# Earlier loads in the dense passes of a two-layer graph transformer: K and V ahead of queries, weights fetched during the last edge group

### What does this kernel compute?

```python
# N = 3125 nodes, D = 256, 8 heads of 32, 100000 edges plus one self edge per node, 2 layers
h = layernorm(x) @ w_in + b_in
for l in range(2):
    xn = layernorm(h, ln1_g[l], ln1_b[l])
    q, k, v = xn @ wq[l] + bq[l], xn @ wk[l] + bk[l], xn @ wv[l] + bv[l]
    scores = einsum("ehd,ehd->eh", q[dst], k[src]) / sqrt(32)
    attn = softmax of scores over the edges of each dst        # segment max, exp, segment sum
    agg = segment_sum(attn * v[src], dst)
    h = h + agg @ wo[l] + bo[l]                                # after terms that cancel
    xn2 = layernorm(h, ln2_g[l], ln2_b[l])
    h = h + gelu(xn2 @ w1[l] + b1[l]) @ w2[l] + b2[l]
x = x + h
y = layernorm(x)
out = x + layernorm(y + mixture of the 2 experts (of 8) chosen by a router)
```

### What was edited?

- Dense weights (`w_up`, `w_down`, `w_qkv`, `w_sq`, biases) move to the end of `ring`, into the slots that the last edge group of 4 blocks doesn't use; they are loaded in SyncE's queue ahead of that group's stores (`next_weights`), no longer after the edge stage.
- `V`, `h` and `homes` of batch it+2 are requested inside batch it (`next_vh`, `next_homes`), as soon as their buffers are free, no longer at the start of batch it+1.
- The last batch of `mid` computes and stores all K and V before its queries. GpSimd's first gathers of layer 1 then wait for K, V and `h` alone; the second block waits for the end of the pass, the fourth for the stored queries. ScalarE stages the gather indices before that end.
- The batch loops (`batches`, `pairs`) are unrolled in Python in place of loops on the engines. Their callers drop the engine argument; these lines are left out below.

```diff
@@ -244,12 +244,19 @@
         h_b = part(BT * D, TN).rearrange("p (j c) -> p j c", j=BT)
         tok = part(BT * D, TN).rearrange("p (j c) -> p j c", j=BT)
         tok_T = part(2 * BT * TN).rearrange("p (a n) -> p a n", a=2)
+        kv_b = part(BT * ROW, TN).rearrange("p (j c) -> p j c", j=BT)
+        at_tokens = o
+        o = RING - (2 * FFN + FFN // P * D + 2 * 3 * D + 2 * D + 3 * D + 2 * D)
+        assert o >= (SLOTS - LASTG) * QD * ROW
+        w_up = part(2 * FFN).rearrange("p (a n) -> p a n", a=2)
+        w_down = part(FFN // P * D).rearrange("p (f n) -> p f n", f=FFN // P)
+        at_weights = o
         w_qkv = part(2 * 3 * D).rearrange("p (a n) -> p a n", a=2)
         w_sq = part(2 * D).rearrange("p (a n) -> p a n", a=2)
-        kv_b = part(BT * ROW, TN).rearrange("p (j c) -> p j c", j=BT)
         row_qkv = part(3 * D, TN)
         bias_sq, bias_down = part(D, TN), part(D, TN)
-        at_tokens = o
+        assert o == RING
+        o = at_tokens
         qf = part(BT * QC, TN).rearrange("p (j c) -> p j c", j=BT)
         qr = part(BT * QC, TN).rearrange("p (j c) -> p j c", j=BT)
         h_second = part(BT * D, TN).rearrange("p (j c) -> p j c", j=BT)
...
@@ -376,18 +381,21 @@
         t_sum = kv_b.rearrange("p j c -> p (j c)")[:, BT * D:BT * D + NBATCH * D].rearrange("p (b c) -> p b c", b=NBATCH)
         MLP_CUT = ((0, 3 * TN), (3 * TN, 2 * TN))
 
-        def batches(eng, one):
-
-            with eng.Fori(0, NBATCH - 1) as it:
-                one(it, False)
-            one(NBATCH - 1, True)
-
-        def pairs(eng, one):
-
-            with eng.Fori(0, NBATCH // 2) as i:
-                one(i * 2, False, 0)
-                one(i * 2 + 1, False, 1)
-            one(NBATCH - 1, True, 0)
+        def batches(one):
+
+            for it in range(NBATCH):
+                one(it, it == NBATCH - 1)
+
+        def pairs(one):
+
+            for it in range(NBATCH):
+                one(it, it == NBATCH - 1, it % 2)
+
+        def late_kv(j):
+            return bank[4 + j % 4][0:TN, :]
+
+        def late_q(j):
+            return bank[(2, 3, 0, 1, 5)[j]][0:TN, 0:D]
 
         def q_bank(third, i):
...
@@ -541,17 +549,20 @@
                     sp.dma_start(own_v[:, :, :], rows(kv_in, it, D, ROW)).then_inc(s["x_in"], 16)
                     sp.dma_start(h_n[kind][:, :, :], rows(h_dram, it)).then_inc(s["x_in"], 16)
 
+                def next_vh(it):
+                    if it < NBATCH:
+                        sp.wait_ge(s["tok"], o.turn1(it - 1) + 1)
+                        load_vh(it)
+
                 def batch(it, last, p):
 
                     if last and kind == "mid":
                         for x in range(2):
                             positions(x, x, G)
-                    if not last:
-                        hold(sp, s["tok"], o.turn1(it) + 1, S["sp_passed"])
-                        load_vh(it + 1)
-                        if kind == "last":
-                            hold(sp, s["stat"], o.norm1(it) * BT + BT, S["sp_passed"])
-                            load_x(it + 1)
+                    if kind == "last" and not last:
+                        sp.wait_ge(s["stat"], o.norm1(it) * BT + BT)
+                        load_x(it + 1)
+                        next_vh(it + 2)
                     hold(sp, s["done"], it + 1, S["sp_passed"])
                     sp.dma_start(rows(h_dram, it), h_of[p]).then_inc(S["h_out"], 16)
                     if kind == "mid":
@@ -559,6 +570,8 @@
                             hold(sp, s["kvc"], it * BT + j + 1, S["sp_passed"])
                             sp.dma_start(kv_out.rearrange("(t p) c -> p t c", p=TN)[:, bass.ds(it * BT + j, 1), :],
                                          kv_b[:, j:j + 1, :]).then_inc(S["kv_out"], 16)
+                            if j == 2:
+                                next_vh(it + 2)
                         hold(sp, s["q_done"], it + 1, S["sp_passed"])
                         sp.dma_start(rows(q_tab[0:N, :], it), qf).then_inc(S["q_out"], 16)
                     hold(sp, S["h_out"], it * 16 + (no * NBATCH + 1) * 16, s["out_free"])
@@ -570,7 +583,8 @@
                 load_vh(0)
                 if kind == "last":
                     load_x(0)
-                pairs(sp, batch)
+                next_vh(1)
+                pairs(batch)
                 if kind == "mid":
                     q_tiles(NBATCH * 4, QT - NBATCH * 4)
 
@@ -604,6 +618,8 @@
                         positions(k + 2, par, blocks_of(k + 2))
                     if not first:
                         put(k - 1, 1)
+                    if nn == LASTG:
+                        next_weights()
                     if nn:
                         put(k, 0)
                     else:
@@ -611,6 +627,9 @@
                             put_pair(k, i)
 
                 in_groups(step)
+
+            def next_weights():
+                load_w("mid", 0)
 
             sp.sem_inc(S["agg_out1"], 16)
             load_w("in", 0)
@@ -636,17 +655,19 @@
 
             sp.wait_ge(S["edges_over"], 1)
             firsts(0)
-            load_w("mid", 0)
             staggered("mid")
             kv_in = kv_table2
+
+            def next_weights():
+                load_w("last", 1)
+                sp.dma_start(w_qkv[:, 0, 0:2 * NEXP].rearrange("p (a n) -> p a n", a=2), A["L0_ffn_Wr"].rearrange("(a p) n -> p a n", p=P)).then_inc(S["gate_in"], 16)
+                sp.dma_start(row_qkv[0:1, 0:NEXP], A["L0_ffn_br"].rearrange("(a n) -> a n", a=1)).then_inc(S["gate_in"], 16)
+                sp.dma_start(row_qkv[0:1, D:2 * D], A["L0_ffn_gamma"].rearrange("(a n) -> a n", a=1)).then_inc(S["gate_in"], 16)
+                sp.dma_start(row_qkv[0:1, 2 * D:3 * D], A["L0_ffn_beta"].rearrange("(a n) -> a n", a=1)).then_inc(S["gate_in"], 16)
+
             edges(1)
             sp.wait_ge(S["edges_over"], 2)
             firsts(1)
-            load_w("last", 1)
-            sp.dma_start(w_qkv[:, 0, 0:2 * NEXP].rearrange("p (a n) -> p a n", a=2), A["L0_ffn_Wr"].rearrange("(a p) n -> p a n", p=P)).then_inc(S["gate_in"], 16)
-            sp.dma_start(row_qkv[0:1, 0:NEXP], A["L0_ffn_br"].rearrange("(a n) -> a n", a=1)).then_inc(S["gate_in"], 16)
-            sp.dma_start(row_qkv[0:1, D:2 * D], A["L0_ffn_gamma"].rearrange("(a n) -> a n", a=1)).then_inc(S["gate_in"], 16)
-            sp.dma_start(row_qkv[0:1, 2 * D:3 * D], A["L0_ffn_beta"].rearrange("(a n) -> a n", a=1)).then_inc(S["gate_in"], 16)
             staggered("last")
 
...
@@ -742,19 +763,24 @@
                     hold(pool, s["rs_step"], no + 1, S["pool_passed"])
                     gps.tensor_tensor(rs[:, :], rs[:, :], half[0:TN, :], ALU.pow).then_inc(s["rs_ready"], 1)
 
+                def next_homes(it):
+                    if it < NBATCH:
+                        pool.wait_ge(s["tok"], o.turn1(it - 1) + 1)
+                        homes(it)
+
                 def batch(it, last, p):
-                    if not last:
-                        hold(pool, s["tok"], o.turn1(it) + 1, S["pool_passed"])
-                        homes(it + 1)
                     if kind == "last" and not last:
                         root(o.norm1(it))
+                        next_homes(it + 2)
                     root(o.norm2(it, last))
                     if kind == "mid" and not last:
                         root(o.norm1(it))
+                        next_homes(it + 2)
 
                 homes(0)
                 root(0)
-                pairs(pool, batch)
+                next_homes(1)
+                pairs(batch)
 
             def gathers(layer):
                 def group(k, par, n, begin):
@@ -763,6 +789,10 @@
                         if begin and layer == 0 and par == 0 and i == 1:
                             pool.wait_ge(PS["in"]["q_cp"], NT)
                             pool.wait_ge(S["q_out"], NT * 16)
+                        if begin and layer and par == 0 and i == 1:
+                            pool.wait_ge(S["pass_over"], 2)
+                        if begin and layer and par == 0 and i == 3:
+                            pool.wait_ge(S["q_out"], (NT + NBATCH) * 16)
                         if begin and layer == 0 and par == 1 and i == 0:
                             pool.wait_ge(S["pass_over"], 1)
                             pool.wait_ge(S["pens_in"], G * 16)
@@ -797,9 +827,7 @@
             links(0)
             staggered("mid")
             pool.wait_ge(S["kv_out"], 2 * NT * 16)
-            pool.wait_ge(S["pass_over"], 2)
             pool.wait_ge(S["h_out"], 2 * NBATCH * 16)
-            pool.wait_ge(S["q_out"], (NT + NBATCH) * 16)
             table = kv_table2
             gathers(1)
...
@@ -993,6 +1021,21 @@
                             project(o.turn0(it), o.free_proj(it))
                         turn(o.turn2(it, last))
                         pe.wait_ge(s["bank_free"], (o.free_mlp(it, last) if last else o.free_proj(it)) + (BT + 3))
+                        if last:
```

(59 more changed lines are left out.)

### What did one profiled run look like?

The page is one execution under the profiler, slowest core; times in us unless marked ns, Lnnn a source line. Parts: engine busy times, 40 slices in busy tenths (PEclk is TensorE's granted clock), DMA queues, the critical chain, the costliest instruction groups (busy, mean ns, idle before and its releaser), DMA issues. The chain is left out here.

```text
span 3436.4 us, 29877 instructions
## 1 busy us (share of the span) xinstructions
PE 2271.4 (66%) x7207; PEld 1529.5 (45%) x7207; DVE 2488.2 (72%) x3966; ACT 1334.6 (39%) x3895; POOL 1840.6 (54%) x1938
## 2 busy tenths in 40 slices
PE   5745656666665666688855565666666665778797
PEld 3423434344443433455633343443333343556676
DVE  5687888888888888344337888888888888444333
ACT  1224444454444444121214444545444443221222
POOL 4137777777777774211027777777777774221000
PEclk8876776666677676799976767667777677789899
DMA  3357887777778775222237887777787775221101
GB/s 99 110 155 228 246 246 243 241 242 246 243 243 250 242 241 175 80 68 79 75 120 225 248 246 241 242 244 245 242 249 243 241 240 178 68 69 52 43 30 38
DMA packets 246224, 623.31 MB, mean 181 GB/s; under 512 B 46779, under 2 KB 102259, under 8 KB 246074
## 3 DMA queue, kind: packets, MB, share of 16 engines
q0 software_dynamic: 149904, 471.38, 46.1%
q1 hardware_dynamic: 96170, 150.25, 12.9%
HBM read 526.62 MB, written 94.78 MB: 181 GB/s over the span
## 5 line engine op out<-in xcount | busy, mean ns | idle before, releaser
L774 POOL DMA_INDIRECT ring<-kv_table,stage_ix x1760 | 1677.2, 953 | 616.9 <-issue 548.9
L1028 PE MATMUL bank<-ring,hot_w 128*128 128x272 f32 x1760 | 721.8, 551 | 501.4 <-DVE ring L1959 452.7
L1015 PE MATMUL bank<-qs,hot_q 128*128 x1760 | 692.3, 535 | 375.9 <-DVE ring L1936 326.9
L1028 PEld LDWEIGHTS bank<-ring,hot_w 128*128 128x128 f32 x1760 | 424.9, 263 | 780.5 <-DVE ring L1959 617.9
L1936 DVE TENSOR_TENSOR ring<-ring,bank 128x1024 f32<-128x1024 f32 x440 | 532.8, 1211 | 299.1 <-DMA ring<-kv_table,stage_ix 272.6
L1015 PEld LDWEIGHTS bank<-qs,hot_q 128*128 128x128 f32 x1760 | 446.1, 264 | 530.0 <-issue 439.8
L1941 DVE TENSOR_REDUCE s<-ring 128x32 f32<-128x1024 f32 x440 | 532.8, 1211 | 4.2
L1243 ACT ACTIVATE hot_q<-pos_b,row_of 128x128 f32<-128x128 bf16 x880 | 301.0, 392 | 10.5 <-DMA pos_b<-rel_d 9.2
L1953 DVE TENSOR_TENSOR bank<-ring,bank 128x512 f32<-128x512 f32 x440 | 300.8, 684 | 0.0
L1950 DVE TENSOR_TENSOR ring<-ring,bank 128x512 f32<-128x512 f32 x440 | 296.8, 675 | 0.0
L1959 DVE TENSOR_TENSOR ring<-ring,bank 128x512 f32<-128x512 f32 x440 | 294.7, 670 | 0.4
(11 more groups left out here) (325 smaller groups left out, 2277.1 us busy)
## 6 DMA issues: line engine op xcount, KB each, us to landing
agg_d<-stage_o SPq DMA_DIRECT2D x108, 544.0 KB, 4.4
ring<-kv_table,stage_ix POOLq DMA_INDIRECT x1760, 3.8
pos_b<-rel_d SPq DMA_DIRECT2D x54, 256.0 KB, 5.6
kv_table<-ring SPq DMA_DIRECT2D x50, 250.0 KB
h_dram<-ring SPq DMA_DIRECT2D x15, 625.0 KB
ring<-h_dram SPq DMA_DIRECT2D x15, 625.0 KB
ring<-in_x_dram SPq DMA_DIRECT2D x10, 625.0 KB
ring<-kv_table SPq DMA_DIRECT2D x10, 625.0 KB
```

What stands on the lines that cost most here:

```text
L774: gps.indirect_dma_start(out=chunk[:, par * G + i, j, :], out_offset=None, in_=table, in_offset=bass.IndirectOffsetOnAxis(ap=stage_ix[:, p ...
L1015: mm = ten.matmul(q_bank(third, i)[:, 0:QC], hot_q[:, i % 4, a * P:(a + 1) * P], qs[:, bass.ds(t * QC + a * QC, QC)], start=(a == 0), stop ...
L1028: mm = ten.matmul(b_acc[i % 2][:, lo - OWN:MC], hot_w[:, i % 4, :], chunk[:, s, j, lo:ROW], start=(j == 0), stop=(j == QD // 2 - 1), skip_ ...
```

### What were the times without the change?

| what | value |
|---|---|
| time, median of 3 runs | 3432.01 us (3430.51 to 3436.08) |
| profiled execution: time, span | 3438.19 us, 3436.4 us |
| busy: VectorE, TensorE, GpSimd, ScalarE | 2488.2, 2271.4, 1840.6, 1334.6 us |
| MLP matmuls of `mid` and `last` (lines 976 and 988), busy | 174.4 and 183.6 us |
| gathers of both edge stages (line 774), 1760 of them | 1677.2 us busy, 953 ns of one |

### What did the forecast say?

It took TensorE as the bound in the dense passes, with GpSimd's gathers almost without pause in the edge stage. 29 + 36 + 9 + 4 + 10 = 88 us, less a few for collisions, gave 3350 us, range 3328 to 3382.

### What happened to the run time?

Faster: a run takes 2.5% less time than it did.

The changed kernel took 3347.86 us (median of 4 runs, 3346.31 to 3348.14) against 3432.9 us for the kernel before beside it; the ratio is 0.9751, 95% interval 0.9734 to 0.9768. The profiled execution's span went from 3436.4 to 3344.2 us.

What follows compares the result with a forecast made beforehand.

Steps and rivals of the forecast that it cites:

- colliding transfers: Edge stage's end: transfers that now collide with its last stores; a few us taken off the 88 us sum.
- The main term: Dense passes: rows requested a batch ahead let TensorE run batches back to back; 29 us in `mid`, about 36 in `last`.
- The weights' term: Heads of both passes: early weights start `mid` sooner, about 9 us; the wait for `h` in `last` mostly goes, about 4.
- The term for K and V ahead of queries: Layer 1's edge stage: first gather near 1762 in place of 1772.76 moves the whole stage; about 10 us.
- The way to a slower kernel that the forecast named: Denser passes: TensorE throughout at 317 ns against 220, up to 158 us more, about 3,500 us; slower given 0.03.
- Unrolled loops: Batch loops unrolled: counted as nothing.

### Why the forecast of 3350 us came out at 3347.86, and which of its terms was too large

The forecast was a sum of 88 us, of which some 6 were taken off for colliding transfers (3432.01 less 3350 is 82.0); the measured gain is 85.0 us. The main term holds in mechanism and size. The weights' term holds once the collision is counted. The term for K and V ahead of queries was too large by 3.3 us. That the total is within 2.1 us is partly luck, since this miss is made up by some 3 us that no part of the change accounts for.

**The main cause: rows requested a batch ahead.** In three batches of each dense pass TensorE stood still because VectorE, which works in program order, sat in the next batch's head (the first instructions of a batch) waiting for `h`. The request for `h` was in SyncE's program behind waits for the stores of the batch before. This is SyncE's timeline of the kernel before, for one batch of `mid`:

```profile
1619.29 10.58 SPq L560 DMA_DIRECT2D kv_table<-ring  x5
1630.68 0.28 SPq L563 DMA_DIRECT2D q_tab<-ring  x1
1642.99 0.43 SPq L449 DMA_DIRECT2D qs<-q_tab  x1
1643.79 0.31 SPq L541 DMA_DIRECT2D ring<-kv_table  x1
1644.29 2.37 SPq L542 DMA_DIRECT2D ring<-h_dram  x1
```

From 1630.96 to 1642.99 nothing is issued: SyncE waits for the stored queries to land, and then the loads go out. VectorE has `h` only at 1658.09, in the middle of the MLP's second matmul. In the changed kernel the load of `h` for the corresponding batch is issued two batches ahead, between that batch's K/V stores (its SyncE timeline):

```profile
1586.33 5.37 SPq L571 DMA_DIRECT2D kv_table<-ring  x3
1591.75 0.47 SPq L549 DMA_DIRECT2D ring<-kv_table  x1
1592.27 7.58 SPq L550 DMA_DIRECT2D ring<-h_dram  x1
1599.97 7.48 SPq L571 DMA_DIRECT2D kv_table<-ring  x2
```

VectorE has it at 1611.90, and the second matmul begins at 1615.41. The load takes longer (19.6 us against 13.8 from issue to use) and VectorE still waits 12.79 us, but this wait ends before TensorE needs VectorE. The forecast was 29 us for `mid` and 36 us for `last`, 65 in all. With the early requests alone taken out of the changed kernel it took 3414.58 us, 66.7 us more, and its trace gives back 31.5 us in `mid` and 35.0 in `last`. The step was right in mechanism and size. The gathered aggregates are requested earlier too, and no run separates them from the rows; but in the kernel before they were not what came late: for the batch above GpSimd starts the last of their gathers at 1627.43, 30.7 us before VectorE goes on, and for one of `last` at 3016.61, 13.7 us before, and in both VectorE's wait is ended by `h`.

The Trainium skill, page "DMA: Bandwidth & Descriptors", section "Anatomy of one DMA — SWDGE (gpsimd) path", says that the DMA engines themselves do not wait on semaphores and that a wait happens on the issuing sequencer before dispatch. The trace agrees for SyncE's queue, by the 12.0 us without an issue above.

**Part of that gain is TensorE's clock.** The pause cost more than its length, since the matmuls behind it ran slowly: 32 of them took 10.14 us where 80 take 17.59 us in an undisturbed batch, which is 7.04 us for 32. The windows of the two traces show it. A line gives the window and its length, then the busy time (and instructions) of TensorE, its weight loads, VectorE, ScalarE and GpSimd, then the granted clock (1.00 is the 2.4 GHz level, 0.50 the 1.2 GHz level, and a figure between is a mean over both), the DMA engines' busy share and GB/s. First the kernel before ahead of one pause, then in and behind it, then the changed kernel in the same part of a batch:

```profile
1648.00:1659.00 11.00, 10.50 (x48) 8.87 (x48) 0.84 (x4) 0.27 (x1) 0.00 (x0) 1.00 0.29 98
```

```profile
1658.00:1666.00 8.00, 1.26 (x7) 0.77 (x5) 7.77 (x13) 0.00 (x0) 0.00 (x0) 0.73 0.00 0
1666.00:1676.00 10.00, 10.00 (x34) 8.14 (x35) 1.92 (x6) 0.00 (x0) 0.00 (x0) 0.70 0.00 0
```

```profile
1615.00:1632.00 17.00, 16.59 (x77) 14.44 (x78) 6.96 (x14) 0.36 (x1) 0.00 (x0) 1.00 0.22 63
```

So this pause in `mid` was worth 9.8 us (6.74 of idle time and 3.10 of slower matmuls). The Trainium skill, page "TensorE: Matmul & The Clock Gate", section "HAM oscillation — how this bites in real kernels", describes this: bursts that are separated by waits for data start again at the slower clock. The trace agrees, with 0.70 behind the pause against 1.00 without one. The way to a slower kernel that the forecast named, that the denser passes would run at the slow rate throughout, did not happen: over the whole of `mid` and of `last` the granted clock is 0.96 in the changed kernel, where it was 0.93 and 0.90.

**Weights during the last edge group: 13 us forecast, less what collides; 8.6 measured.** With the weights loaded after the edge stage again the changed kernel took 3356.51 us, 8.6 us more. That both heads would start sooner held. From the first link gather (GpSimd's first gather by `link_ix`, right behind the edge stage) to the head of `mid` it was 38.5 us before and 28.3 after, 10.2 us for 9 forecast, and the head now waits for the aggregates; in `last` it was 32.5 and 29.0, 3.6 us for 4 forecast. The forecast's 9 has a slip in its working: a head 2 us behind the gather that started at 1391.58, in place of 1404.54, is 11 us. It came 4.3 us behind its last gather (1387.87 to 1392.13), and the gathers themselves came 1.5 us sooner after the first link gather, which makes the 10.2.

What the early weights cost is in the edge stages. Their transfers go out with a stage's last stores, and these land later. From a stage's last gather to the first link gather it takes 32.7 to 33.3 us, over both layers, in the traces of the three kernels that load the weights afterwards (the kernel before, the same with its loops unrolled, the changed one with the weights loaded after the edge stage), and 33.2 to 36.5 us in those of the three that load them early (the changed kernel, the same with rows requested late, the same with Q, K and V together). The means differ by 1.9 us, some 3.7 us for the two stages. The changed kernel's own trace shows the delay ahead of `last` alone, 35.0 us in place of 32.7. The heads' 13.8 us less 3.7 are 10.1 us, 1.5 more than the 8.6 measured and within the spread of that kernel's runs (3355.12 to 3359.8 us). The forecast had named this collision and taken some 6 us off for it without a sum; by these means it cost about 4.

**K and V ahead of queries: 10 us forecast, 6.7 measured.** With Q, K and V of the last batch computed together again the changed kernel took 3354.56 us, 6.7 us more. That GpSimd's first gather moves the whole stage was right: in that kernel VectorE's first scores came 2.1 us earlier, and the stage's last gather still 7.4 us later. The size failed in the store that still stands ahead of the gather. These are VectorE's first and last K/V rows of the last batch, in the kernel before and in the changed one:

```profile
1748.50 0.43 DVE L1893 TENSOR_TENSOR ring<-bank,ring 125x256 f32<-125x256 f32 x1 [5.91 <-PE bank L1002]
...
1759.40 0.60 DVE L1895 TENSOR_TENSOR ring<-bank,ring 125x256 f32<-125x256 f32 x1
```

```profile
1704.28 0.43 DVE L1937 TENSOR_TENSOR ring<-bank,ring 125x256 f32<-125x256 f32 x1 [5.14 <-PE bank L1030]
...
1711.38 0.61 DVE L1938 TENSOR_TENSOR ring<-bank,ring 125x256 f32<-125x256 f32 x1
```

Counted from the first of them, the last one now ends after 7.7 us (1704.28 to 1711.99) in place of 11.5 (1748.50 to 1760.00), 3.8 us sooner; and from there to the first gather it is 9.3 us (to 1721.24) in place of 12.8 (to 1772.76), 3.5 us sooner, since the gather no longer waits for Q's rows. The sum is 7.3 us. The forecast had put the first gather 10.8 us earlier, at 1762, which left too little for the landing of the last K/V rows: 5.8 us behind the end of the last one by these figures, where it took 9.3. From the first K/V row to the first gather the three traces with Q, K and V together have 23.3 to 24.3 us and the three with K and V ahead 16.8 to 17.0, so the gain lies between 6.3 and 7.5 us.

**Unrolled loops: nothing forecast, nothing measurable.** The kernel before with its batch loops unrolled took 3432.97 us against 3431.58; the ratio is 0.9999 (0.9990 to 1.0008).

**The books.** The three parts undone one at a time give back 66.7 + 8.6 + 6.7 = 82.0 us of the 85.0 us measured. Against the later 15 runs of the kernel before (3431.58 us) the gain is 83.7 us. The remaining 2 to 3 us are no larger than the spread of a single kernel's runs (3351.65 to 3356.13 us for the one with Q, K and V together) and than what the interval for the unrolled loops leaves open, and no run isolates them.

### What carries over to other kernels?

When an engine that works in program order stands between a DMA and the bottleneck, follow the late row back to the queue that issued it: here the bottleneck's idle time was named after VectorE, VectorE's after a load, and the load had been held up by a wait for a store that it did not depend on. Put a load into the issuing queue where its buffer becomes free, ahead of waits that other work needs, and it need not be fast so long as it lands before the bottleneck's next demand. Price a TensorE pause by the matmuls behind it as well as by its own length, and price a prefetch into a busy stage by what it delays there.

### What did the runs show of the hardware that was not expected?

In the profiles GpSimd's gathers have a median of 949 ns in the kernel before and in the one with loops unrolled alone, and of 946 ns in the changed kernel and in all three made from it, though the instructions that issue them are the same. Layer 1's edge stage, from its first gather to its last, takes 1103.0 and 1103.6 us in the first two and 1099.6 to 1100.8 us in the other four. The profiled executions of the first two took 3438.19 and 3442.33 us where the medians of these kernels are 3432 and 3433 us, so these 3 us may belong to the execution and not to the kernel. No run tells these apart, and what sets the pace stays open.
